# Banded attention in a decoder block: bf16 parts stacked from SBUF to SBUF, four heads per weighing group, one output projection per tile

### Which function is being tuned?

```python
def _L0_xattn_ref(mask, encodings, w_in, b_in, w_out, b_out, w_ct, b_ct, local_size):
    n, e, t = mask.shape          # 64 sequences, e = 64, t = 256 (normalised x, sliced by sequence)
    d = e // H                    # H = 8 heads of 8
    x = jnp.transpose(mask, (0, 2, 1))
    q, k, v = jnp.split(x @ w_in.T + b_in, 3, axis=-1)      # then split in heads
    scores = jnp.einsum('bqhd,bkhd->bhqk', q, k) / jnp.sqrt(d)
    band = jnp.abs(idx[:, None] - idx[None, :]) <= local_size      # 64
    attn = softmax(jnp.where(band, scores, neg))
    o = jnp.einsum('bhqk,bkhd->bqhd', attn, v).reshape(n, t, e) @ w_out.T + b_out
    y = relu(transpose(o)) * encodings
    return jnp.einsum('nit,io->not', y, w_ct) + b_ct[None, :, None]

x = x + _L0_attn_ref(_layernorm(x), ...)
x = x + _L0_xattn_ref(_layernorm(x), ctx, ...)
x = x + _L0_ffn_ref(_layernorm(x), ...)
```

### What does the change do?

The scratch in DRAM goes. Each tile's parts are copied from SBUF to SBUF by 18 transfers (nine blocks of 8 partitions for QS and for KS, 64 KB each). ACT waits for these to land, no longer for the store, before it overwrites the parts. A weighing group holds four heads (four column strips of PE) and one key half instead of two heads, and the order in which scores are computed follows. The output projection and the ReLU run once per tile, both units side by side in column halves, instead of once per unit; On gets two buffers.

```diff
-            def stack(i, p, half):
+            def stack(i, p):
 
                 after(sp, s_mm, 2 * SUB * (i - 1))
                 sp.sem_inc(held, 1)
                 sp.wait_ge(part_s[2], i + 1)
                 sp.sem_inc(held, 1)
-                sp.dma_start(scratch[p].rearrange("w j c t -> c w j t"), parts[:, :, :, :]).then_inc(put[p], 16)
-                sp.wait_ge(put[p], 16 * (half + 1))
-
-                q, k = (scratch[p][w].rearrange("j (d g) t -> j d (g t)", d=D8) for w in range(2))
-                sp.dma_start(QS[p][0:ROWS, :, :].rearrange("r g t -> r (g t)"),
-                             q.rearrange("a d n -> (a d) n").unsqueeze(0)
-                             .to_broadcast([3, 3 * D8, 2 * NH * KEYS])).then_inc(got[p], 16)
-                for m in range(3):
-                    r = m * 3 * D8
-                    sp.dma_start(KS[p][r:r + 3 * D8, :, :].rearrange("r g t -> r (g t)"),
-                                 k[m:m + 1].to_broadcast([3, D8, 2 * NH * KEYS])).then_inc(got[p], 16)
+                for a in range(3):
+                    for j in range(3):
+                        r = (3 * a + j) * D8
+                        sp.dma_start(QS[p][r:r + D8, :, :], parts[:, 0, j, :]).then_inc(got[p], 16)
+                        sp.dma_start(KS[p][r:r + D8, :, :], parts[:, 1, a, :]).then_inc(got[p], 16)
...
             def score(u, b, p, n):
 
-                hp, kt = n // 2, n % 2
+                hp, kt = 2 * (n // 4) + n % 2, n // 2 % 2
...
-            def weigh(u, b, p, n):
-                hp, kt = n // 2, n % 2
-                pe.wait_ge(exp_s, SUB * u + n + 1)
-                if n == 0:
+            def weigh(u, b, p, w):
+
+                half, kt = w // 2, w % 2
+                pe.wait_ge(exp_s, SUB * u + 2 * w + 2)
+                if w == 0:
                     after(pe, o_s, u)
-                for h in range(2):
-                    g = 2 * hp + h
-                    r, c = 32 * (g % 4), (g // 4) * KEYS + kt * T
-                    m = nc.tensor.matmul(bO[r:r + 32, c:c + SPAN], VA[p][:, kt, b * NH + g, :],
-                                         PT[n % 4][:, h, :], start=(kt == 0), stop=(kt == 1),
+                for h in range(4):
+                    r, c = 32 * h, half * KEYS + kt * T
+                    m = nc.tensor.matmul(bO[r:r + 32, c:c + SPAN], VA[p][:, kt, b * NH + 4 * half + h, :],
+                                         PT[(2 * w + h // 2) % 4][:, h % 2, :], start=(kt == 0), stop=(kt == 1),
                                          skip_group_check=True, tile_position=(0, r))
                 m.then_inc(pv_mm, 1)
...
-            def out_project(u, b):
-                pe.wait_ge(on_s, u + 1)
+            def out_project(i):
+                pe.wait_ge(on_s, 2 * (i + 1))
                 for g in range(2):
-                    m = nc.tensor.matmul(m1[b * T:(b + 1) * T, 0:KEYS], wout[:, g, :], On[:, g * KEYS:(g + 1) * KEYS],
-                                         start=(g == 0), stop=(g == 1))
+                    for b in range(2):
+                        m = nc.tensor.matmul(m1[b * T:(b + 1) * T, 0:KEYS], wout[:, g, :],
+                                             On[b][:, g * KEYS:(g + 1) * KEYS], start=(g == 0), stop=(g == 1),
+                                             skip_group_check=True, tile_position=(0, b * T))
                 m.then_inc(out_mm, 1)
...
-                            pe.wait_ge(got[1 - p], 16 * 4 * (t + p + 1))
+                            pe.wait_ge(got[1 - p], 16 * STACKED * (t + p + 1))
...
-                    if n >= 2:
-                        weigh(u, b, p, n - 2)
+                    if n >= 3 and n % 2 == 1:
+                        weigh(u, b, p, (n - 3) // 2)
...
                     if n == 6 and b == 1 and has_tile(t, k, 2):
-                        act.wait_ge(put[1 - p], 16 * (t + p + 1))
+                        act.wait_ge(got[1 - p], 16 * STACKED * (t + p + 1))
                         part(i + 2, 0)
```

More of the change, by code:

```diff
@@ L934, in banded_attention @@
         SUB = 8
+        GROUPS = 4
+        STACKED = 18
         ident32 = sb("b_ident32", [P, P])
@@ L974, in banded_attention @@
         rDn = sb("b_rDn", [P, 2 * KEYS])
-        On = sb("b_On", [P, 2 * KEYS])
+        On = [sb(f"b_On{b}", [P, 2 * KEYS]) for b in range(2)]
         yr = sb("b_yr", [P, HID])
@@ L985, in banded_attention @@
         m2h = m2[:, :].bitcast(BF16)
-        scratch = [nc.dram_tensor(f"b_scratch{p}", [2, 3, P, KEYS], BF16, kind="Internal").ap() for p in range(2)]
         loaded = sem("b_loaded")
@@ L1003, in banded_attention @@
         v_s = sem("b_v")
-        put = [sem(f"b_put{p}") for p in range(2)]
         got = [sem(f"b_got{p}") for p in range(2)]
@@ L1092, in _ @@
             load_ctx(0, 0)
-            stack(0, 0, 0)
+            stack(0, 0)
             max_rows(0, 0, 0)
@@ L1098, in slot @@
                 if b == 0 and has_tile(t, k, 1):
-                    stack(i + 1, 1 - p, t + p)
+                    stack(i + 1, 1 - p)
                 if has_next_unit(t, k):
@@ L1121, in project_v @@
             def project_v(i):
-                after(pe, relu_s, 2 * i - 3)
+                after(pe, relu_s, i - 2)
                 after(pe, v_s, i)
@@ L1213, in slot @@
                         project_qk(i + 2)
[L1214 to L1219, removed]
+                    if n == 7 and b == 0 and not first:
+                        pe.wait_ge(v_s, i + 2 if has_tile(t, k, 1) else TILES)
+                        out_project(i - 1)
                     if n <= 3 and has_next_unit(t, k):
                         if n == 0 and b == 1:
-                            pe.wait_ge(got[1 - p], 16 * 4 * (t + p + 1))
+                            pe.wait_ge(got[1 - p], 16 * STACKED * (t + p + 1))
                         for m in range(2 * n, 2 * n + 2):
@@ L1231, in slot @@
                         project_v(i + 2)
-                    if n >= 2:
-                        weigh(u, b, p, n - 2)
+                    if n >= 3 and n % 2 == 1:
+                        weigh(u, b, p, (n - 3) // 2)
             project_qk(0)
             project_v(0)
-            pe.wait_ge(got[0], 16 * 4)
+            pe.wait_ge(got[0], 16 * STACKED)
             for m in range(SUB):
@@ L1247, in _ @@
             sums(last)
-            pe.wait_ge(relu_s, last)
-            out_project(last, 1)
+            out_project(TILES - 1)
             combine(TILES - 1)
@@ L1271, in exps @@
                 act.wait_ge(s_mm, SUB * u + n + 1)
-                after(act, pv_mm, SUB * u + n - 3)
+                after(act, pv_mm, GROUPS * u + n // 2 - 1)
                 nc.scalar.activation(PT[n % 4][:, :, :].rearrange("p h t -> p (h t)"), bS[n % 2][:, 0:2 * SPAN],
@@ L1281, in inverse_sums, with relu @@
                 nc.scalar.activation(rDn[:, :], lD[:, :], ACT.Exp, scale=-1.0).then_inc(ln_s, 1)
-            def relu(u, b, i):
-                act.wait_ge(out_mm, u + 1)
+            def relu(i):
+                act.wait_ge(out_mm, i + 1)
                 after(act, y_s, i)
-                nc.scalar.activation(yr[b * T:(b + 1) * T, :], m1[b * T:(b + 1) * T, 0:KEYS], ACT.Relu,
-                                     bias=bo[b * T:(b + 1) * T, :]).then_inc(relu_s, 1)
+                nc.scalar.activation(yr[:, :], m1[:, 0:KEYS], ACT.Relu, bias=bo[:, :]).then_inc(relu_s, 1)
             def turned(u):
@@ L1296, in slot @@
                 for n in range(SUB):
-                    if n == 7 and not first:
-                        relu(u - 1, 1 - b, i - 1 if b == 0 else i)
                     exps(u, n)
@@ L1308, in slot @@
                     if n == 6 and b == 1 and has_tile(t, k, 2):
-                        act.wait_ge(put[1 - p], 16 * (t + p + 1))
+                        act.wait_ge(got[1 - p], 16 * STACKED * (t + p + 1))
                         part(i + 2, 0)
+                if b == 0 and not first:
+                    relu(i - 1)
                 if b == 0 and has_tile(t, k, 2):
@@ L1320, in _ @@
             turned(0)
-            act.wait_ge(put[0], 16)
+            act.wait_ge(got[0], 16 * STACKED)
             part(1, 0)
@@ L1326, in _ @@
             inverse_sums(UNITS - 1)
-            relu(UNITS - 1, 1, TILES - 1)
+            relu(TILES - 1)
         @block.vector
@@ L1368, in take_v @@
                 dve.wait_ge(v_mm, i + 1)
-                after(dve, pv_mm, 2 * SUB * (i - 1))
+                after(dve, pv_mm, 2 * GROUPS * (i - 1))
                 nc.vector.tensor_tensor(VA[p][:, :, :, 0:D8].rearrange("p c g d -> p (c g) d"),
@@ L1383, in take_o @@
             def take_o(u):
-                dve.wait_ge(pv_mm, SUB * (u + 1))
+                dve.wait_ge(pv_mm, GROUPS * (u + 1))
                 after(dve, den_mm, u)
@@ L1387, in take_o, with divide @@
                 nc.vector.tensor_copy(Os[:, :], bO[:, :]).then_inc(o_s, 1)
-            def divide(u):
+            def divide(u, b, i):
                 dve.wait_ge(ln_s, 2 * (u + 1))
```

(10 more changed lines are left out.)

### What does the profiler show before the change?

The page is one execution under the profiler, slowest core; times in us unless marked ns, Lnnn a source line. Parts: engine busy times, 40 slices in busy tenths (PEclk is TensorE's granted clock), DMA queues, the critical chain, the costliest instruction groups (busy, mean ns, idle before and its releaser), DMA issues. The chain is left out here.

```text
span 3161.8 us, 50273 instructions
## 1 busy us (share of the span) xinstructions
PE 2225.7 (70%) x15141; PEld 1605.5 (51%) x15141; DVE 1743.8 (55%) x3879; ACT 1034.6 (33%) x2439; POOL 859.5 (27%) x1158
## 2 busy tenths in 40 slices
PE   5888877887888877884677777666777777543653
PEld 4766766676766766673333333333333333322442
DVE  5777887778777887783333333333333333585110
ACT  2333333343333333331233333333333333320110
POOL 2433344334433344332111111111111111002553
PEclk8999999999999999996788888888888888655555
DMA  2000000000000000000111111111111111311444
GB/s 86 1 1 0 0 1 1 1 0 1 1 0 1 0 1 1 1 1 32 43 45 46 49 46 48 46 47 47 44 44 44 44 47 42 111 40 45 98 96 109
DMA packets 77458, 103.40 MB, mean 33 GB/s; under 512 B 9248, under 2 KB 70752, under 8 KB 72544
## 3 DMA queue, kind: packets, MB, share of 16 engines
q1 hardware_dynamic: 69664, 91.94, 8.6%
q0 software_dynamic: 7680, 10.33, 1.8%
HBM read 74.76 MB, written 30.89 MB: 33 GB/s over the span
## 5 line engine op out<-in xcount | busy, mean ns | idle before, releaser
L1379 DVE TENSOR_REDUCE b_nm<-b_bM 128x2 f32<-128x384 f32 x512 | 265.8, 552 | 477.4 <-PE b_bM L1139 467.3
L1273 ACT ACTIVATE b_PT<-b_bS 128x384 f32<-128x384 f32 x512 | 249.6, 488 | 695.1 <-PE b_bS L1162 691.7
L1134 PE MATMUL b_bM<-b_band,b_identb 128*128 128x384 bf16 x512 | 193.0, 377 | 357.5 <-DMA b_KS<-b_scratch 342.5
L882 POOL TENSOR_TENSOR a_LM<-a_LT,a_level 128x384 f32<-128x384 f32 x320 | 332.2, 1069 | 128.7 <-DVE a_LT L715 128.7
L313 PE MATMUL a_bP<-a_Ti,a_LM 128*128 128x128 f32 x1536 | 225.3, 288 | 87.4 <-DVE a_Ti L743 85.1
L1134 PEld LDWEIGHTS b_bM<-b_band,b_identb 128*128 128x128 bf16 x512 | 54.8, 107 | 432.1 <-issue 326.1
L517 ACT COPY a_Pi<-a_bP 128x384 f32<-128x384 f32 x256 | 122.4, 478 | 430.2 <-PE a_bP L313 430.2
L313 PEld LDWEIGHTS a_bP<-a_Ti,a_LM 128*128 128x128 f32 x1536 | 193.2, 195 | 124.4 <-DVE a_Ti L743 86.1
L1456 POOL CAST b_NP<-b_nm 128x16 bf16<-128x16 f32 x64 | 28.7, 448 | 817.2 <-DVE b_nm L1379 817.2
L1175 PE MATMUL b_bO<-b_PT,b_VA 128*32 128x192 f32 x2048 | 233.5, 338 | 7.0 <-ACT b_PT L1273 6.6
L334 PE MATMUL a_bB<-a_Xi,a_Pi 128*128 128x128 f32 x1536 | 217.3, 281 | 0.0
(11 more groups left out here) (205 smaller groups left out, 4433.4 us busy)
## 6 DMA issues: line engine op xcount, KB each, us to landing
b_QS<-b_scratch SPq DMA_DIRECT2D x32, 576.0 KB
b_KS<-b_scratch SPq DMA_DIRECT2D x96, 192.0 KB
b_scratch<-b_parts SPq DMA_DIRECT2D x32, 384.0 KB, 2.7
e_wgu<-in_w_gu SPq DMA_DIRECT2D x48, 192.0 KB, 2.6
e_rows<-e_hw SPq DMA_DIRECT2D x32, 152.0 KB, 1.8
e_wdn<-in_w_dn SPq DMA_DIRECT2D x48, 96.0 KB, 2.9
b_ctx<-in_ctx SPq DMA_DIRECT2D x32, 128.0 KB, 2.0
e_acc<-x_residual SPq DMA_DIRECT2D x2, 2048.0 KB, 12.8
```

Of the source, the lines that this page charges most:

```text
L882: nc.gpsimd.tensor_tensor(LM[:, l, f, :, :], LT[:, f, :, :], level[:, l:l + 1, :].to_broadcast([P, 3, P]), ALU.mult).then_inc(LM_s[f], 1)
L1134: nc.tensor.matmul(o[:, 0:2 * SPAN].rearrange("p (h k) -> p h k", h=2), identb[:, :], band[:, qt:qt + 1, :].to_broadcast([P, 2, SPAN]), st ...
L1273: nc.scalar.activation(PT[n % 4][:, :, :].rearrange("p h t -> p (h t)"), bS[n % 2][:, 0:2 * SPAN], ACT.Exp).then_inc(exp_s, 1)
L1379: nc.vector.tensor_reduce(nm[:, qt, 2 * hp:2 * hp + 2], bM[n % 2][:, 0:2 * SPAN].rearrange("p (h k) -> p h k", h=2), AX.X, ALU.max, negate ...
```

### How fast was the old version?

| what | value |
|---|---|
| median of 3 runs | 3169.5 us (3168.35 to 3169.83) |
| span of the profiled execution | 3161.8 us |
| PE busy | 2225.7 us (70%) |
| DVE busy | 1743.8 us (55%) |
| ACT busy | 1034.6 us (33%) |
| POOL busy | 859.5 us (27%) |
| HBM traffic | 74.76 MB read, 30.89 MB written |

### What was predicted before the run?

PE, waiting once per tile for KS rows, was taken as the bound. A path 3.4 to 8.4 us shorter, weighing and projection 1 to 2.5, clock 1 to 2: about 9 us per tile, 280 over 31, giving 2885 us (2780 to 3000).

### Did it help?

Change in run time: +3.0%.

| | before | after |
|---|---|---|
| median of 4 runs | 3168.93 us | 3262.64 us |
| ratio, 95% interval | | 1.0299 [1.0280, 1.0318] |
| span of the profiled execution | 3161.8 us | 3275.8 us |
| PE busy | 2225.7 us | 2141.7 us |
| PE idle before the first matmul of the maxima | 357.5 us | 520.9 us |

What follows compares the result with a forecast made beforehand.

Steps and rivals of the forecast that it cites:

- What bounds the kernel: Attention stage, once per 128-token tile: PE sets the pace and stands still waiting for KS rows, 10.1 us each.
- The cost of issuing: Transfer queue, each tile: 21 issues at 0.47 to 0.71 us each take 9.9 to 14.9 us.
- The landing: End of each tile's new path: 2.7 us after the issues, making the path 12.6 to 17.6 us instead of 21.
- The way to the other side: Transfer queue: 512-byte pieces need over 1.1 us per transfer, path 25 us, kernel about 3270 us; slower had chance 0.05.
- The weighing groups and the single projection: Half of each tile that no wait hides: four heads per group and one projection save 1 to 2.5 us.
- The clock: PE's work behind each tile's standstill: a shorter standstill gives back 1 to 2 us of clock.
- The size of the gain: Whole kernel: about 9 us per tile, 280 us over 31 tiles, down to 2885 us.
- ACT's later wait: Before ACT overwrites the parts: it now waits for the landing, but the overwrite is late in the second half, long after.

### Why was the prediction wrong?

The main cause of the outcome: each of the 18 transfers writes 64 KB into eight neighbouring SBUF partitions, and into such a group the DMA engines bring only 54 to 56 GB/s. That makes some 21 us for the 1180 KB of a tile, where the loads from DRAM with the store ahead of them had taken 21.0 us from first issue to PE's restart; with 24.4 us the new path is longer. It is shown by one run in which, for eight of the nine blocks of eight rows, the rows went to every eighth partition instead of eight neighbours, with everything else kept: 104 GB/s, a path of 15.5 us, and 2977.8 us, 0.941 of the kernel before, instead of 3262.6 us, 1.030.

- What bounds the kernel: right. PE waits once per tile for the stacked rows, 342.5 us in all before and 520.3 us after. A run with 2 of the 18 transfers took 2697.6 us, its wait was 9.3 us, and no other chain took over.
- The cost of issuing: the pitch was right. Forecast was 0.47 to 0.71 us; measured was 0.65 us, and the 18th issue ended 13.3 us after the first began. The forecast counted 21 issues up to PE's restart, the last three for the rows of maxima. The matmul that stands still waits for the 18 alone, and the rows of maxima are awaited by a later matmul, so three issues (1.4 to 2.1 us by the forecast pitch) were too many in that sum.
- The landing: this step failed. The forecast put 2.7 us, the landing of the store to scratch, behind the last issue, as if the engines kept up with the queue. PE went on 11.1 us behind the last of the 18 issues. A transfer of 64 KB needs 1.2 us at 54 GB/s, nearly twice the pitch of its issue, and so a backlog grows with each one; it also reached the queue, whose last two issues took 1.46 and 1.27 us instead of 0.61. The store whose landing was borrowed reads all partitions and writes DRAM, and says nothing on writing into eight partitions. The Trainium skill, page SBUF — State Buffer, section "Door 1: The DMA port swizzle", has the rule: neighbouring partitions in groups of four share one of 16 ports of 27.2 GB/s each. By that rule, as an estimate from its figure, eight neighbours reach two ports, 54.4 GB/s, and every eighth partition of 0 to 63 reaches four, 109 GB/s. This case's traces agree with the first, at 54 to 56 GB/s. For the second they show 104 GB/s, which is about what the issues alone allow (64 KB every 0.64 us), so the limit of four ports isn't shown. That ports are the reason is the Trainium skill's account; the runs show that the places of the rows decide.
- The way to the other side: the prediction named it, transfers of 512-byte pieces that need over 1.1 us each on the queue, a path of 25 us, 3270 us, and gave slower only 0.05. Time and path came out almost so (24.4 us, 3262.6 us), and a transfer took 1.2 us, but the place was another: the cost lay in moving the bytes into neighbouring partitions, not in the queue, whose issues took 0.65 us, and for the most part not in the 512-byte pieces. Pieces of 1 KB brought only 58 to 60 GB/s and 3193.9 us, some 58 us less by the ratios to the kernel before, where spreading the rows brought some 280. The rate could have been questioned from the trace of before: its own loads took most of their path at 80 GB/s, and nothing in it showed SBUF-to-SBUF transfers of that size.
- The weighing groups and the single projection: right in mechanism, too large in effect. Weighing four heads at a time instead of two brought PE's time for it from 233.5 to 136.3 us over the whole execution. With the DRAM route put back, and the new groups and the one output projection per tile kept, the kernel took 3145.6 us, 0.9955 of the kernel before: 14 us, under 0.5 us per tile where 1 to 2.5 had been forecast. PE was busy for 79.0 us less, but 42.0 us of it turned into a longer wait for the same loads, and 11.0 us into a wait for the rows of maxima.
- The clock: wrong in sign, as a consequence. The forecast had a shorter standstill give back 1 to 2 us per tile. The standstill became longer (15.8 us per tile for 10.1), and the granted clock behind it stayed at 0.50, the lower level of 1.2 GHz; PE's busy time fell by 84.0 us, though weighing alone fell by 97.2, so the rest took 13 us more. The run with 2 of the 18 transfers, almost without the standstill, had a clock of 1.00 over 100 us of this stage, and PE was busy for 72.6 us less with the same instructions, 2.3 us per tile.
- The size of the gain, had the landing been as forecast: with the spread rows the path was 15.5 us, inside the forecast 12.6 to 17.6 us, and the kernel took 186 us less than before, 6 us per tile where 9 had been forecast. Even there PE went on 4.0 us behind the last of the 18 issues, not 2.7. It arrives earlier, too, and still stands some 7 us per tile, 232.6 us in all, and the clock gave back next to nothing: outside weighing PE was busy for 1991.1 us (2127.5 - 136.4), where the kernel before had 1992.2. So the time lies in the forecast range of 2780 to 3000 us, but well above its 2885.
- ACT's later wait: right. ACT now waits until the stacked rows have landed before it overwrites the parts. In 300 us of the kernel after, its casts into the parts stood idle for 6.6 us, 6.4 of them for POOL.

Left open: what one more change to the placement would bring. At 104 GB/s the issues set the pace; moving all the bytes with fewer issues wasn't tried.

### What carries over to other kernels?

Ask of each transfer where its destination rows lie, not only how large it is: a copy into eight neighbouring partitions ran at 54 GB/s here, the same copy into eight partitions eight apart at 104. Where a matmul only sums over stacked rows, their order is free as long as both operands share it, so they can be spread at no cost. And before a chain is shortened by cutting one leg (here the store to DRAM, 2.8 us of 21), price the leg that takes its place by its own bytes and rate; issue pitch plus one landing time holds only while the engines keep up with the queue.

### What did the runs show of the hardware?

- Where the destination rows lie decides the rate of a transfer within SBUF: 64 KB into eight neighbouring partitions ran at 54 to 56 GB/s, into eight partitions eight apart at 104, with the same packets.
- DMA share misleads as a measure of progress. 0.66 with 54 GB/s and 0.39 with 103 GB/s belong to the same number of transfers, packets and bytes; only the places of the rows differed.
- Packet size mattered little between SBUF and SBUF, into eight neighbouring partitions: 1 KB instead of 512 bytes gave 58 to 60 GB/s instead of 54 to 56.
- The loads from scratch of the kernel before kept a DMA share of 0.19 at 80 GB/s, three engines of 16 at 27 GB/s each. The Trainium skill, page DMA: Bandwidth & Descriptors, section "Why a DMA increments its semaphore by 16 and not by 1", says that a transfer spreads over the largest number of engines, up to 16, that divides the outermost sizes of both sides. By that rule a leading broadcast of three copies gives three engines, and the trace of the kernel before agrees with its 0.19. By the same rule the transfers into eight rows have eight engines wherever the rows lie, and those into 16 rows have 16. The trace doesn't number the engines, but its count of packets under 512 bytes agrees: 12960 with eight neighbouring rows and with eight spread ones, at 54 as at 104 GB/s, and 17056, eight more per transfer, where 512 transfers write 16 rows. If it is eight engines, the share of 0.66 is more than the 0.50 that eight of 16 can fill with one packet each at a time, so it counts packets that overlap on one engine.
